# Causal attentions: expert rows gathered and merged two to a unit, a lead two units shorter, keys ahead of gathers

## What was changed

Gathers and merges stand two to a step instead of one, so that the norms come two steps earlier in `plan`, and LEAD falls by two (l1s 12 to 10, a1 13 to 11). Where a unit's keys are made on GpSimd and a sample has four units (l1s), `keys` now stands ahead of the planned gathers and inverse deviations of its step; in the attentions with one unit per sample it stays where it was.

```diff
     if merge:
-        plan += [(i, "gather", i) for i in range(2 * TT)] + [(2 + i, "merge", i) for i in range(2 * TT)]
-        off = 2 + 2 * TT
+        plan += [(i // 2, "gather", i) for i in range(2 * TT)] + [(2 + i // 2, "merge", i) for i in range(2 * TT)]
+        off = 2 + TT
...
                 if not per_unit and inside(nn) and un == 0:
                     lay_values(bn, posn)
+                if U == 4 and not per_unit and inside(n2):
+                    keys(n2, b2, u2, pos2)
                 for when, what, i in sorted(plan, key=lambda p: (-p[0], p[2])):
...
                 if bob is not None and inside(nn) and un == 0:
                     preset(bn)
-                if not per_unit and inside(n2):
+                if U == 1 and inside(n2):
                     keys(n2, b2, u2, pos2)
```

## The computation

```python
x = x + _L0_ffn_ref(_layernorm(x), ...)     # out = sum over the token's two experts of we * expert(x)
# first causal attention (l1s): 16 heads of 8
q, k, v = _heads(x @ Wq + bq), _heads(x @ Wk + bk), _heads(x @ Wv + bv)
att = jnp.einsum('bhqd,bhkd->bhqk', q, k) * scale
att = jnp.where(causal[None, None], att, -jnp.inf)
y = jnp.einsum('bhqk,bhkd->bhqd', jax.nn.softmax(att, axis=-1), v)
...
x = x + _L1_ffn_ref(_layernorm(x), ...)     # again two experts per token
# second causal attention (a1): 16 heads of 32, masked after the softmax
a = jax.nn.softmax(jnp.einsum('bhsd,bhtd->bhst', q, k) * D ** (-0.5), axis=-1)
a = a * (jnp.arange(t)[None, :] > jnp.arange(s)[:, None])
o = jnp.einsum('bhst,bhtd->bhsd', a, v)
```

## Where the time went without the edit

| | before |
| --- | --- |
| median of 3 runs | 2532.41 us |
| the profiled execution | 2532.65 us, span 2530.9 us |
| TensorE busy | 2155.4 us (85%) |
| VectorE busy | 1814.2 us (72%) |
| ScalarE busy | 1335.6 us (53%) |
| GpSimd busy | 1248.2 us (49%) |
| gathers of l1s (64) | 390.4 to 675.9 us, first to last start |
| gathers of a1 (64) | 1053.5 to 1423.5 us, first to last start |

### One profiled run, no edit

How to read it: one execution, slowest core, us unless ns; L and a number is a source line. 1 busy time by engine, 2 the same in 40 slices (tenths; PEclk the granted TensorE clock), 3 DMA queues, 4 the chain that set the end, 5 groups by cost and what they waited for, 6 DMA issues and landing times. The chain is left out here.

```text
span 2530.9 us, 66143 instructions
## 1 busy us (share of the span) xinstructions
PE 2155.4 (85%) x21764; PEld 1647.5 (65%) x21764; DVE 1814.2 (72%) x4646; ACT 1335.6 (53%) x2819; POOL 1248.2 (49%) x1944
## 2 busy tenths in 40 slices
PE   5868996999978779499999987799688999997855
PEld 3558994666656568467777766566467888875523
DVE  5975554666658866488888858677698866667887
ACT  2434552334335456355555547344377888873466
POOL 4547625555524467477777745333264343324333
PEclk9968997999989879799999998899898999998977
DMA  8022211000000223200000000000000312110000
GB/s 310 12 112 76 76 51 29 14 12 13 11 1 1 78 74 104 63 13 11 10 9 10 7 14 8 10 1 0 19 1 5 99 59 63 58 42 15 1 11 23
DMA packets 82027, 96.62 MB, mean 38 GB/s; under 512 B 16720, under 2 KB 61136, under 8 KB 79760
## 3 DMA queue, kind: packets, MB, share of 16 engines
q1 hardware_dynamic: 73616, 77.12, 9.5%
q0 software_dynamic: 8192, 16.79, 2.3%
HBM read 56.51 MB, written 37.36 MB: 37 GB/s over the span
## 5 line engine op out<-in xcount | busy, mean ns | idle before, releaser
L1705 DVE TENSOR_TENSOR l2f_h_lo<-l2f_h,l2f_h_hi 128x512 fp32r<-128x512 f32 x256 | 187.2, 763 | 100.8 <-ACT l2f_h_hi L1626 100.7
L999 POOL TENSOR_TENSOR a_pm<-a_pt,tri_post 128x256 f32<-128x256 f32 x256 | 179.8, 732 | 89.2 <-ACT a_pt L655 88.6
L795 DVE TENSOR_REDUCE l1s_negm<-l1s_s 128x6 bf16<-128x768 f32 x128 | 123.1, 962 | 108.5 <-PE l1s_s L476 108.4
L1633 ACT ACTIVATE l2f_h<-l2f_f,ahead 128x512 f32<-128x512 f32 x256 | 174.2, 688 | 49.5 <-DVE l2f_h_lo L1705 32.4
L795 DVE TENSOR_REDUCE a_negm<-a_s 128x4 bf16<-128x1024 f32 x128 | 156.2, 1220 | 34.6 <-PE a_s L476 32.8
L655 ACT ACTIVATE l1s_pt<-l1s_st 128x768 f32<-128x768 f32 x128 | 96.9, 811 | 154.7 <-PE l1s_st L514 154.7
L1800 POOL TENSOR_TENSOR l2f_acc<-l2f_tmp,l2f_acc 128x512 f32<-128x512 f32 x56 | 72.9, 1302 | 207.2 <-DVE l2f_tmp L1723 207.2
L1626 ACT ACTIVATE l2f_h_hi<-l2f_h 128x512 fp32r<-128x512 f32 x256 | 154.5, 633 | 0.0
L655 ACT ACTIVATE a_pt<-a_st 128x1024 f32<-128x1024 f32 x128 | 126.6, 1066 | 2.8 <-PE a_st L514 2.8
L671 ACT ACTIVATE a_q_hi<-a_pa 128x256 fp32r<-128x256 f32 x64 | 24.5, 383 | 186.8 <-PE a_pa L442 186.8
L1519 PE MATMUL l2f_f<-l2f_x_hi,l2f_w_hi 128*128 128x512 f32 x256 | 101.8, 398 | 1.2 <-POOL l2f_w_lo L1787 1.2
(11 more groups left out here) (548 smaller groups left out, 7004.1 us busy)
## 6 DMA issues: line engine op xcount, KB each, us to landing
expert_rows<-zeros SPq DMA_DIRECT2D x16, 1056.0 KB, 16.9
l2f_wrow<-weights_by_expert SPq DMA_DIRECT2D x64, 256.0 KB, 3.2
l0f_w<-in_l0f_w SPq DMA_DIRECT2D x8, 640.0 KB, 9.7
l0f_x_in_sb<-expert_rows SPq DMA_DIRECT2D x72, 64.0 KB
expert_rows<-l0f_y SPq DMA_DIRECT2D x72, 64.0 KB, 1.6
l1f_x_in_sb<-expert_rows SPq DMA_DIRECT2D x72, 64.0 KB
expert_rows<-l1f_y SPq DMA_DIRECT2D x72, 64.0 KB
ahead<-in_l2f_w SPq DMA_DIRECT2D x6, 512.0 KB, 4.5
```

Of the source, the lines that this page charges most:

```text
L795: dve.tensor_reduce(dst, src, AX.X, ALU.max, negate=True).then_inc(max_done, 1)
L999: last = pool.tensor_tensor(pm[:, par, heads_, kt, :], pt[:, par, heads_, kt * (T + P):kt * (T + P) + P], K["tri_post"][:].unsqueeze(1).br ...
L1633: act.activation(h[:, j], psum_f[j][:], ACT.Gelu, bias=col(e, j)).then_inc(h_ready, 1)
L1705: dve.tensor_tensor(h_lo[:, pos % 2, j], h[:, j], h_hi[:, pos % 2, j].bitcast(F32), ALU.subtract)\
```

## A guess before measuring

In the first causal attention no engine is full and each unit's chain waits for GpSimd's keys; in the second TensorE has no gap. Late keys 18 to 24, merges at most 5, ramps saving 2 to 4: net about +18, 2550 us (2530 to 2566).

## Measured

Slower: a run takes 1.3% more time than it did.

The kernel with the change takes 2565.98 us (median of 6 runs, 2564.07 to 2567.48), the one before 2532.1 us beside it (2528.22 to 2535.91): ratio 1.0134, 95% interval 1.0121 to 1.0147.

What follows compares the result with a forecast made beforehand.

Steps and rivals of the forecast that it cites:

- late keys: First causal attention: second unit's keys end near 517.6, about 1.5 us after TensorE's read, in each sample; 18 to 24 us.
- 1.1 to 1.5 for 16 samples: First causal attention: the keys' lateness in us per sample, taken over 16 samples as 18 to 24 us.
- The second causal attention: Doubled merges push second maxima by up to 0.7 us, 0.4 of it free: at most 0.3 x 16, 5 us.
- its net: Whole kernel: late keys, second attention's merges and savings in the ramps together, about +18 us.
- The ramps: Starts of the two causal attentions: the shorter lead saves some 2 to 4 us in both.
- The other side: Keys arrive in time, projecting step loses a merge (0.35 us per sample); with ramps 2523 us; faster 0.13, same 0.13.

## Afterwards

### Why the prediction had the cause right and the size short by half

It said slower, 2550 us, by late keys in the first causal attention (16 heads of 8); the time is 2566, at the upper end of its range of 2530 to 2566.

**Late keys: right, and the main cause of the outcome.** The forecast laid out GpSimd's queue in the step that projects a new sample, from the end of k_f (the projected keys): two key products, deviations, slot copy, two gathers, values, then the second unit's keys, about 1.5 us after TensorE wants them. The trace after shows that queue, and TensorE waits 1.41 to 1.72 us for those keys in 13 of the 16 samples; the step from a sample's first unit to its second grew from 4.61 to about 6.1 us. With only the gathers paired, in the steps around the projection, the kernel took 2559.69 us; with the same pairs two steps off (and a lead two units shorter), 2531.24. That is 28 us from the place of the gathers. With the values' layout (1.10 us) moved behind the keys in the changed kernel, 18.5 of its 34 us came back.

**The size of that term: wrong, 18 to 24 us for what measured 27.4.** The step that failed is "1.1 to 1.5 for 16 samples": it priced the wait, and not the lower clock of TensorE that follows it. Before, the granted clock of this attention was 1.00 from 420 to 735 us; after, it is 0.96 on the mean. In one sample TensorE was busy 0.89 of 2.50 us and then ran at 0.50, the lower of its two levels (1.2 GHz), for about 3 us. Six samples have a step from the first unit to the second of 7.5 to 8.4 us where seven have 6.1 to 6.2; with the two steps behind them this makes 11.4 us more. The Trainium skill, "TensorE: Matmul & The Clock Gate", section "Part 1: The HAM clock gate", says that TensorE's clock is gated between 1.2 and 2.4 GHz by how busy the engine has been lately; the trace shows these two levels, 1.00 up to the wait and 0.50 behind it. Late keys at the full clock make another 19.7 us in that step; 3.7 came back in the step from the fourth unit to the next sample's first. That 19.7 lies inside the forecast's 18 to 24 is in part luck: 13 samples were late and not 16, and each by 1.41 to 1.72 us and not by 1.1 to 1.5. With waits of 0.36 to 0.67 us in place of 1.41 to 1.72, in the kernel with the values behind the keys, the clock stayed at 1.00.

**The second causal attention: right in its mechanism, the upper end of its price.** The forecast gave at most 0.3 us a sample, up to 5 us, where the doubled merges push the second maxima beyond the 0.4 us that TensorE leaves them, and its net counted next to nothing of that. Measured: a wait of 0.37 us, 5.2 us in all. Two merges beside GpSimd's mask products took 1.56 us, where two at the start of this attention, with no such product beside them, took 0.61. The Trainium skill, "GPSIMD Engine Reference", section "1. Specifications", says that GpSimd shares its SBUF interfaces with VectorE, with contention for VectorE's instructions that have two SBUF inputs; the trace agrees in so far as these merges, of that kind, are slow beside GpSimd's products.

**The ramps: wrong.** The forecast let the shorter lead save 2 to 4 us in the two ramps. Measured: 1.0 us saved in the first attention, 2.0 lost in the second. The loss holds across the runs: the start of the second attention took 30.1 to 31.3 us in the four traces that have it as before, and 32.1 to 33.3 in the four that have it changed. There the next samples' gathers now stand in pairs on GpSimd between the parts of the first sample's norms, here in front of the scale and shift that VectorE waits for (timeline of GpSimd, then of VectorE, after):

```profile
1091.85 0.72 POOL L920 TENSOR_TENSOR a_rstd<-a_veps,half 128x2 f32<-128x2 f32 x1
1092.77 1.12 POOL L930 DMA_INDIRECT a_got<-expert_rows,a_slot  x1 [0.20 <-issue]
1094.19 0.96 POOL L930 DMA_INDIRECT a_got<-expert_rows,a_slot  x1 [0.30 <-issue]
1095.18 0.73 POOL L939 TENSOR_TENSOR l_base<-l_base,ahead 128x256 f32<-128x256 f32 x1
```

```profile
1092.61 0.60 DVE L779 TENSOR_SCALAR l_base<-l_base,a_mv,a_rstd 128x128 f32<-128x128 f32 x2 [2.75 <-POOL a_rstd L920]
...
1096.95 0.49 DVE L763 BATCH_NORM_STATS2 a_st<-l_base 128x6 f32<-128x128 f32 x2 [3.22 <-POOL l_base L942]
```

Before, these two waits were 0.99 and 2.24 us.

**The sum.** 27.39 - 0.97 + 5.21 + 2.04 makes 33.7 us, against the forecast's 18. Of the 16 between them, the late keys with their clock are about 6 over the middle of their range, the ramps 4, and the second attention 5, which the net left nearly out.

**The other side**, that the keys arrive in time and the projecting step gets shorter because a merge leaves it, did not happen; that step, from the third unit to the fourth, is 5.86 us at the median before and after.

### What to carry to other kernels

When work is moved ahead of other work in a queue that runs in order, look at what it waits for: what stands behind a wait for another engine starts only when the wait ends, so the queue has to be summed from the end of that wait to the next result that someone needs. In this kernel the same four gathers, two to a step, cost 28 us in two steps of a sample and nothing in the other two; the place in the period counted, not the number to a step. A new gap on TensorE is priced with the clock that may follow it, read from the granted clock, and not from the wait alone: here 11.4 us beside 19.7.

### What the runs showed that was not expected

Gaps of nearly the same length do not all lower the clock: TensorE waited 1.61 us in one sample and ran at half clock behind it, and 1.41 us in the next with the clock at 1.00, so that steps of 7.5 to 8.4 and of 6.1 us alternate for most of the attention. Length alone does not decide it: a wait of 1.52 us in the changed kernel left the clock at 1.00, and one of 1.41 us, with only the gathers paired in the same steps, was followed by 0.50. And a gather in front of one unit's keys costs at the start of an attention too: with the keys ahead and all else as before, the first exponential of the first causal attention came 2.7 us sooner after its first gather, and the kernel took 2527.51 us.
